# One product per batch for the projection, with the bias rows stacked under the weights

### Which function is being tuned?

```python
# x: (16, 64, 250) f32; D = 128 features; H = 125 tokens of each parity
x_sp = depthwise_conv3(x, conv_w) + conv_b              # 64 channels
x_mixed = einsum('btc,dc->btd', x_sp^T, lin_w) + lin_b + emb.mean(axis=0)
h = layernorm(x_mixed) * ln_g + ln_b
n = layernorm(h); Q, K, V = n@k0, n@k1, n@k2
A = softmax(Q K^T / 8); A[row c0] = 0                   # c0 from batch 0
h = h + A V
h = h + tril(W2) gelu(tril(W1) layernorm(h) + b1) + b2
```

### Which lines change?

- The bias is no product of its own. For each batch `mix` holds 64 rows of centred weights and 64 rows of centred bias (64 times the bias plus the embedding rows), and the moving data `xc` are one tensor per parity, with the 64 channels of the batch and 64 rows of 1/64. A batch is two products of 128 columns, `start=True`. For that the third tap is an operation of its own for each batch, on 64 partitions, and GpSimd fills the rows of 1/64.
- The bfloat16 split of the bias row on GpSimd and the copy of that row on ScalarE go. VectorE now builds the bias rows and centres half of them.
- The product of query and key weights is centred on VectorE (a sum, a subtraction) ahead of one product, in the place of three products with copies between them.
- gamma, beta and b2 are spread over the partitions by a product of 128 rows (-1, and a zeroed tensor with the line in its first row), in the place of a product of one row.
- For batches 0 to 5 the epsilon goes into the square as a bias `delta`, and GpSimd has no addition there.
- TensorE has 8 warming products ahead, where it had 6, and three fillers; the lists of all engines are anew.

```diff
-                if k == 1:
-                    nc.tensor.matmul(dst, mean_w[:, 0:H], emb_c[:, :].unsqueeze(1).broadcast_to((128, 4, D)),
-                                     start=True, stop=True)
-                else:
...
-                    nc.tensor.matmul(dst, shares_b[:, :], cb_rows[:, :].unsqueeze(1).broadcast_to((128, 4, D)),
-                                     start=True, stop=True)
...
-                last = nc.tensor.matmul(dst, xc[:, k, :].rearrange("c (p a) -> c a p", a=2)[:, a, :], lin_blk[:, :],
-                                        start=False, stop=True, skip_group_check=True)
...
+                pe.wait_ge(conv_ready, 2 * k + 2 if k >= HB else b + 1)
+                for a in range(2):
+                    last = nc.tensor.matmul(x_tile(k, 2 * odd + a), xc[odd][:, k, :].rearrange("c (p a) -> c a p", a=2)[:, a, :],
+                                            mix[:, odd, :], start=True, stop=True)
+                last.then_inc(x_mm, 1)
...
+            def third_tap(b):
+                k, half = b // 2, slice(b % 2 * C, b % 2 * C + C)
                 dve.wait_ge(tap1_ready, k + 1)
...
+                nc.vector.scalar_tensor_tensor(xc[b % 2][half, k, :], x_all[half, k, 2:T + 2], taps[2][half, :], mid,
+                                               ALU.mult, ALU.add).then_inc(conv_ready, 1)
...
+                pe.wait_ge(landed_rows, 16)
+                pe.wait_ge(neg_ones_ready, 1)
+                nc.tensor.matmul(bank_nt[0:H, 0:3 * D], neg_ones[:, :], line[:, :], start=True, stop=True).then_inc(line_mm, 1)
...
+            def qk_product():
+                pe.wait_ge(qk_centred, 1)
+                nc.tensor.matmul(bank_s[1][:, 0:D], qk_c[:, 0, :], qk_c[:, 1, :], start=True, stop=True).then_inc(qk_mm, 1)
```

VectorE's list up to the first batch's moments, anew:

```diff
+            own_tap()
+            centre_odd_lin()
             second_tap(0)
+            high_bias()
+            low_bias()
             third_tap(0)
+            low_mean()
+            third_tap(1)
+            centre_low()
             second_tap(1)
-            third_tap(1)
+            qk_mean()
+            third_tap(2)
+            third_tap(3)
             second_tap(2)
+            qk_centre()
+            third_tap(4)
             scale_x(0)
+            third_tap(5)
+            scale_x(1)
             head_beta(0)
+            head_beta(1)
             moments_1(0)
+            moments_1(1)
             gather_1(0)
```

TensorE's list, its head anew:

```diff
-            keep_warm(6)
-            spread_constants()
-            project_first(0)
-            bias_row()
-            project_first(1)
+            keep_warm(8)
+            spread_line()
+            project(0)
+            project(1)
+            project(2)
+            project(3)
+            project(4)
+            project(5)
+            fill()
+            wv_centre()
             qk_product()
...
+            fill()
+            fill()
+            project(6)
             turn_n1(0)
-            project_half(3, 0)
+            project(7)
             queries(0)
```

More of the change, by code:

```diff
@@ L72, in audio_tower @@
         tok_w = sb("tok_w", [128, 2 * D + 4])
-        lin_t = tok_w[:, 0:D]
+        lin = tok_w[:, 0:D]
         taps = [tok_w[:, D + i:D + i + 1] for i in range(3)]
         conv_b = tok_w[:, D + 3:D + 4]
[L76 to L86, removed]
+        emb_low, bias_high = tok_w[0:C, D + 4:], tok_w[C:, D + 4:]
+        swapped = sb("swapped", [128, D])
+        emb_high, bias_low = swapped[C:, :], swapped[0:C, :]
+        bias_rows = sb("bias_rows", [128, D])
+        line = sb("line", [128, 3 * D])
+        junk = sb("junk", [128, D])
+        neg_mean = sb("neg_mean", [128, 1])
+        rows_mean = sb("rows_mean", [128, 1])
+        low_sum = sb("low_sum", [128, 1])
+        mix = sb("mix", [128, 2, D])
         warm_l = sb("warm_l", [128, 128], BF16)
@@ L111, in audio_tower @@
         tap_a = [sb(f"tap_a{k}", [128, T]) for k in range(4)]
-        xc = sb("xc", [128, NP, T])
+        xc = [sb(f"xc{p}", [128, NP, T]) for p in range(2)]
         h_all = sb("h_all", [H, NB, 2, D])
@@ new lines, in audio_tower @@
+        tri_ready, warm_ready, shares_first, delta_ready, shares_filled, mean_ready, even_lin, odd_lin = (
+            sem(n) for n in ("tri_ready", "warm_ready", "shares_first", "delta_ready", "shares_filled", "mean_ready",
+                             "even_lin", "odd_lin"))
+        high_rows, high_mean, even_rows, low_rows, low_summed, odd_rows = (
+            sem(n) for n in ("high_rows", "high_mean", "even_rows", "low_rows", "low_summed", "odd_rows"))
+        qk_summed, qk_centred, qk_mm, qk_ready, wv_mm, wv_ready, w1_mm, w1_ready = (
+            sem(n) for n in ("qk_summed", "qk_centred", "qk_mm", "qk_ready", "wv_mm", "wv_ready", "w1_mm", "w1_ready"))
@@ L210, in _ @@
             sp.dma_start(x_all[:, 1, 1:T + 1], x_pairs[1]).then_inc(landed_x[1], 16)
+            sp.wait_ge(line_zeroed, 1)
+            sp.dma_start(line[0:1, :], rows).then_inc(landed_rows, 16)
             sp.dma_start(w_sb[:, 0:3 * D], weights[:, 0:3 * D]).then_inc(landed_w, 16)
@@ L228, in _, with head_root_x @@
         def _(pool):
[L229 to L233, removed]
+            def head_root_x(turn, first, count, batches):
+                cols = slice(first, first + count)
                 pool.wait_ge(roots_consts, 2)
-                pool.tensor_tensor(ve_head[:, cols], mv_head[:, cols, 1], eps[:, 0:count], ALU.add).then_inc(ve_x_ready, 1)
-                pool.wait_ge(ve_x_ready, turn)
-                pool.tensor_tensor(root_head[:, cols], ve_head[:, cols], neg_half[:, 0:count], ALU.pow)\
+                pool.wait_ge(xvar_ready, batches)
+                pool.tensor_tensor(root_head[:, cols], mv_head[:, cols, 1], neg_half[:, 0:count], ALU.pow)\
                     .then_inc(root_x_ready, 1)
@@ L257, in shared_root, with second_root @@
                     .then_inc(root_ready, 1)
-            def second_root(first, count):
+            def second_root(n, first, count):
                 cols = slice(first, first + count)
@@ L336, in _ @@
             head_root_1(3)
+            add_eps(3)
             shared_root(0)
+            mask(1)
             add_beta(3)
+            add_eps(4)
             shared_root(1)
             add_beta(4)
+            add_b2(0)
+            add_eps(5)
             shared_root(2)
             add_beta(5)
-            add_b2(0)
+            add_eps(6)
             shared_root(3)
-            add_b2(1)
[L346 to L350, removed]
+            add_beta(6)
+            add_eps(7)
+            shared_root(4)
+            add_beta(7)
+            second_root(1, 0, 8)
+            shared_root(5)
+            add_b2(1)
             add_b2(2)
             add_b2(3)
-            shared_root(5)
             add_b2(4)
-            second_root(8, 8)
-            second_root(16, 8)
+            second_root(2, 8, 8)
+            second_root(3, 16, 8)
+            second_root(4, 24, 4)
+            second_root(5, 28, 2)
             add_b2(5)
-            second_root(24, 4)
-            second_root(28, 2)
-            second_root(30, 2)
             add_b2(6)
             add_b2(7)
+            second_root(6, 30, 2)
             add_b2(8)
@@ L365, in _, with fill @@
         def _(pe):
+            def fill():
+                keep_warm(1)
             def keep_warm(count):
@@ L602, in _ @@
             attend(0)
+            turn_a(1)
             scores(3)
-            turn_a(1)
+            project(10)
             queries(4)
+            values(4)
+            project(11)
             turn_n1(5)
-            values(4)
             turn_a(2)
@@ L617, in _ @@
             queries(6)
+            turn_n1(7)
             values(6)
             attend(3)
-            turn_n1(7)
+            turn_a(4)
+            queries(7)
+            values(7)
             scores(6)
-            queries(7)
-            turn_a(4)
-            values(7)
-            project_bias(6)
             turn_n1(8)
-            project_half(6, 0)
+            project(12)
+            project(13)
             attend(4)
-            project_half(6, 1)
+            turn_a(5)
+            queries(8)
+            turn_n1(9)
             scores(7)
-            queries(8)
-            project_bias(7)
-            turn_a(5)
             values(8)
-            project_half(7, 0)
-            turn_n1(9)
+            attend(5)
+            project(14)
+            project(15)
             turn_a(6)
+            queries(9)
+            turn_n1(10)
+            values(9)
             scores(8)
-            attend(5)
-            queries(9)
-            values(9)
-            turn_n1(10)
-            project_half(7, 1)
-            w1_centre()
-            turn_a(7)
-            scores(9)
-            attend(6)
-            queries(10)
-            values(10)
-            turn_n1(11)
-            turn_a(8)
-            attend(7)
-            scores(10)
+            attend(6)
+            turn_a(7)
+            queries(10)
+            turn_n1(11)
+            scores(9)
```

(210 more changed lines are left out.)

373 lines of the change are left out of this document (139 added, 234 removed).

### Where does the old version spend its time?

The page is one execution under the profiler, slowest core; times in us unless marked ns, Lnnn a source line. Parts: engine busy times, 40 slices in busy tenths (PEclk is TensorE's granted clock), DMA queues, the critical chain, the costliest instruction groups (busy, mean ns, idle before and its releaser), DMA issues.

```text
span 93.2 us, 2018 instructions
## 1 busy us (share of the span) xinstructions
PE 86.9 (93%) x568; PEld 74.3 (80%) x568; DVE 73.5 (79%) x291; ACT 70.7 (76%) x220; POOL 47.6 (51%) x70
## 2 busy tenths in 40 slices
PE   4999789999999999999999999999999999999920
PEld 1356667898999999999999999989996978877820
DVE  4338899996999799599998899699995595887530
ACT  2798699998999999799888938898649965526500
POOL 7108988657564454639529984542009204229200
PEclk9999999999999999999999999999999999999999
DMA  1891000000000000000000000000000003067353
GB/s 16 227 329 67 0 0 0 7 0 0 7 0 0 0 0 4 7 0 0 4 0 0 4 0 7 0 0 0 0 0 0 7 0 110 25 194 217 100 155 88
DMA packets 3845, 3.67 MB, mean 39 GB/s; under 512 B 425, under 2 KB 3834, under 8 KB 3834
## 3 DMA queue, kind: packets, MB, share of 16 engines
q1 hardware_dynamic: 3482, 3.23, 12.3%
q10 hardware_dynamic: 352, 0.30, 1.1%
HBM read 1.49 MB, written 2.05 MB: 38 GB/s over the span
## 4 chain that ended last, share of the span: by engine, by line
PE 81%; DVE 4%; POOL 3%; ACT 3%; DMA 3%; issue 1%; DVEq 0%; POOLq 0%
PE bank_o L520 15%; PE bank_s L495 15%; PE bank_at L507 8%; PE bank_pv L471 7%; PE bank_s L556 7%; PE bank_pv L480 7%; PE bank_nt L546 4%; PE bank_x L393 4%; PE bank_x L534 4%; PE bank_nt L460 4%; PE bank_pv L546 3%; DMA tok_w<-tok_dram 3%; POOL root_head L237 2%; PE bank_o L393 1%; PE bank_x L386 1%
## 5 line engine op out<-in xcount | busy, mean ns | idle before, releaser
L520 PE MATMUL bank_o<-pv,at_sb 125*125 125x129 f32 x128 | 16.8, 273 | 0.0
L263 POOL TENSOR_TENSOR root<-mv,neg_half 125x8 f32<-125x8 f32 (+2 forms) x6 | 7.7, 1281 | 16.9 <-DVE mv L1089 16.9
L520 PEld LDWEIGHTS bank_o<-pv,at_sb 125*125 125x125 f32 x128 | 15.7, 187 | 0.6 <-issue 0.5
L495 PE MATMUL bank_s<-n1t,pv 128*125 128x250 f32 x64 | 16.1, 374 | 0.0
L813 ACT ACTIVATE a<-bank_s,neg_max 125x250 f32<-125x250 f32 x32 | 13.3, 477 | 2.3 <-DVE neg_max L1065 2.3
L821 ACT ACTIVATE at_sb<-bank_at 125x500 f32<-125x500 f32 x16 | 9.5, 595 | 3.2 <-PE bank_at L507 2.7
L495 PEld LDWEIGHTS bank_s<-n1t,pv 128*125 128x125 f32 x64 | 10.8, 187 | 0.8
L287 POOL TENSOR_TENSOR h_all<-h_all,rows_sb 125x512 f32<-125x512 f32 x6 | 7.7, 1275 | 6.7 <-DVE h_all L1036 6.7
L293 POOL TENSOR_TENSOR hb_all<-h_all,rows_sb 125x512 f32<-125x512 f32 (+1 forms) x9 | 10.4, 1174 | 1.0 <-DVE h_all L1076 1.0
L256 POOL TENSOR_TENSOR root_all<-mv_all,neg_half 125x8 f32<-125x8 f32 (+1 forms) x6 | 9.3, 1542 | 3.3 <-DVE mv_all L1060 3.2
L1065 DVE TENSOR_REDUCE neg_max<-bank_s 125x2 f32<-125x500 f32 x16 | 10.7, 666 | 0.1
(11 more groups left out here) (142 smaller groups left out, 186.8 us busy)
## 6 DMA issues: line engine op xcount, KB each, us to landing
out_dram<-hb_all SPq DMA_DIRECT2D x7, 224.0 KB
x_all<-x_dram SPq DMA_DIRECT2D x8, 125.0 KB, 3.2
w_sb<-weights_dram SPq DMA_DIRECT2D x1, 192.0 KB, 3.9
out_dram<-hb_all SPq DMA_DIRECT2D x6, 26.0 KB
tok_w<-tok_dram ACTq DMA_DIRECT2D x1, 130.0 KB, 2.9
w_sb<-weights_dram SPq DMA_DIRECT2D x1, 128.5 KB, 3.4
out_dram<-hb_all ACTq DMA_DIRECT2D x1, 112.0 KB
out_dram<-hb_all SPq DMA_DIRECT2D x1, 112.0 KB
```

The costliest lines, as they stand in the source:

```text
L495: last = nc.tensor.matmul(s_ps[b % 2][:, a, :], p_sb(b)[:, a * H:(a + 1) * H], n1t[b % 2][:, :], start=True, stop=True)
L520: last = nc.tensor.matmul(o_ps[:, a, 0:DV], at_sb[:, c, a * H:(a + 1) * H], v_sb(b, c), start=(c == 0), stop=(c == 1))
```

### What were the times without the change?

| | |
|---|---|
| three runs | 94.65, 98.89, 98.14 us |
| profiled execution | 94.91 us, span of the core 93.2 us |
| TensorE granted clock | 1.00 throughout |
| busy share of the span | TensorE 93%, VectorE 79%, ScalarE 76%, GpSimd 51% |
| chain that ended last | TensorE 81% of the span |
| TensorE busy, 0 to 12.49 us | 10.79 us |
| TensorE busy, 20 to 80 us | 60.00 of 60 us |

### Did it help?

Change in run time: +3.2%.

| | before | after |
|---|---|---|
| executions compared | 94.64 us, median of six | 97.19 to 98.23 us |
| ratio | | 1.032 (1.029 to 1.035) |
| profiled execution | 94.91 us, span 93.2 us | 97.44 us, span 95.7 us |
| first scaling on VectorE starts | 8.27 us | 11.10 us |
| first transpose on TensorE starts | 12.49 us | 16.15 us |

The change made the kernel 3.2% slower. One thing is needed to read the numbers: the kernel before takes about 94.6 us in some executions (6 of 20 here) and 98.0 to 99.4 us in the others, for a reason that stays open, so that over 20 executions of each its median, 98.68 us, even lies above that of the changed kernel, 97.72 us; the ratio and all that follows go by its executions near 94.6 us and by the 17 of the changed kernel from 97.19 to 98.23 us.

A forecast was written before the change was run, and what follows sets the result against it. The head was taken as bound by latency through ScalarE, VectorE and GpSimd, with TensorE full from about 13 us; 94.9 + 0.6 (later fourth transpose) + 0.2 (fuller VectorE) = 95.7 us, range 93.2 to 98.6 us.

The forecast's parts named there:

- the sum of VectorE's head: VectorE from 3.7 us: added operations near 0.4 us each, first scaling at about 9.4 us instead of 8.27 us.
- The added steps ahead of the first scaling: In VectorE's head: bias rows, query-key sum and centring, two third taps a pair, near 0.4 us each; first transpose near 14.3 us.
- What is won back behind the first transpose: In the head: first transpose near 14.3 us, fourth about 22.1 us, only 0.6 us later than before.
- No gain behind the fourth transpose: On TensorE behind the fourth turned batch: projection left is 2.65 us before, 2.58 us after, so nothing gained.
- The two tenths: In the middle: VectorE's fuller list may cost some tenths more, entered in the sum as 0.2 us.
- The other side: In the head: batches follow without gaps, TensorE's saved 2 us count, end at 93.0 us; faster by over 2% had 0.23.
- TensorE's saved 2 us: In the head: TensorE work saved by the change, 2 us, counting only if batches follow each other without gaps.

### Why was the prediction wrong?

The prediction took 95.7 us as likeliest: the 94.9 us of the profiled execution and 0.8 us of loss, which is a gain beside the median of 98.14 us known then. It gave slower by over 2% a chance of 0.28. Measured was 3.2% slower, 97.2 to 98.2 us beside 94.64. The sum had the right sign and a quarter of the size: one term of it was missing, and another was too small.

- **Main cause, missed: VectorE's first two operations wait for GpSimd's fills.** The change has GpSimd fill 3,500 elements a partition with 1/64, 3,250 of them from 2.59 to 5.70 us, while VectorE does its first two operations on data, both in the form with one tensor and scalars (`tensor_scalar`). Beside the fills these took 1.16 and 0.91 us; with the four larger fills held back 0.41 and 0.29 us. The step that failed is the sum of VectorE's head, which took each operation at about 0.4 us "by the neighbouring rows": those rows came from a kernel in which GpSimd was idle between 2.8 and 7.1 us, where these operations lie, and the fills were not priced at all. With the fills held back, first scaling, first transpose and last sum were each 1.14 us earlier, and the time was 96.4 us. With the fills in place and only the form of the two operations changed to one with two tensors, they took 0.48 and 0.29 us, first scaling and last sum were 1.07 us earlier, and the time was 96.2 us. That is the largest single part, 1.14 of the 2.21 us by which the last sum is late.
- **The added steps ahead of the first scaling, seen and nearly right.** The prediction said that the bias rows, the centring on VectorE and the third taps cut in two would put the first scaling at 9.4 us and the first transpose at 14.3 us. Without that wait (the fills held back) they came at 9.96 and 15.01 us, so that the head up to there was taken 0.6 to 0.7 us too cheap. Of that 0.16 us is the transfer of the weights, which landed later than it was taken (3.86 us in the place of 3.7), and a tap of 64 partitions costs what one of 128 does (0.47 us). Leaving out the bias rows made the first scaling 0.89 us earlier, and leaving out the centring of the query and key weights another 0.24 us. With both out and the fills held back the last sum was 1.03 us earlier again, at 89.33 us, beside 89.29 before the change. The first transpose was still 1.42 us later than before the change (13.91 beside 12.49 us); the third taps cut in two and the new order of the lists remain in that kernel, and no run tells them apart.
- **What is won back behind the first transpose, right.** The prediction had 7.8 us from the first transpose to the fourth; it was 7.46 us, beside 8.96 before. This is where the projection done early and the cheaper pairs pay.
- **No gain behind the fourth transpose, right.** It said that the projection left there costs the same (2.65 and 2.58 us). From the fourth transpose to the last sum the kernels took 67.84 and 67.89 us. The two tenths that VectorE's fuller list was to cost in the middle didn't show. What is left behind the start of the last sum was 3.9 us before and 4.2 us after, but also 3.9 us in the changed kernel with the stall and the added steps gone, and 4.5 us with the fills held back: it scatters, and no run ties it to the change.
- **The other side, which had 93.0 us with TensorE's saved 2 us counted.** TensorE still idled in the head of the changed kernel, 1.49 us ahead of its first projection and 0.91 us ahead of the first transpose, so that work taken from it there didn't shorten the head. Even with the stall and both groups of added steps gone, the kernel took 95.5 us (94.9 to 96.2).
- **The halved clock, a rival that falls for this kernel.** TensorE's granted clock was 0.54 from 9.5 to 13.2 us. With the fills held back the clock was full there, and yet the shift was 1.14 us at the first scaling and the same at the last sum; and the one execution of the changed kernel whose clock was 1.00 throughout took 97.38 us, as the others did.

In a sum: of the 2.21 us at the last sum, holding the fills back took away 1.14 us and leaving out the added steps another 1.03 us, which leaves 0.04 us; these are marks of one execution each. In whole times it closes less well. The executions compared have medians of 97.57 us for the changed kernel, 96.40 with the fills held back, 95.49 with the added steps out too, and 94.64 before the change: 1.2, 0.9, and 0.85 us that no run explains. The last step compares two chips: where the kernel without the added steps was timed, the kernel before took 98.5 to 99.3 us in all seven executions.

### What carries over to other kernels?

When a change gives work to an engine that looks idle, look at what it runs beside. Here a fill on GpSimd held up VectorE's `tensor_scalar` on SBUF, but neither its operations with two tensors nor its sum over one (0.27 us beside a fill and without), and in a head in which VectorE's list has no slack the whole wait went through to the end. Either hold the fills back behind those operations, or give the operation a second tensor input (0.48 us in the place of 1.16). Durations read from a trace hold for what ran beside them there; where the change alters the neighbour, they have to be read anew.

### What did the runs show of the hardware?

- VectorE's wait for GpSimd can outlast one fill. In the kernel before with the fills added, the tap of 0.41 us took 1.83 us and ended 0.15 us behind the last fill. In the changed kernel it ended at 4.83 us, near the start of the last fill (4.63 us), and the operation after it was then held to 5.77 us, 0.07 us behind that fill's end. GpSimd lost little: its five fills took 3.11 us in the changed kernel, and 2.97 us where VectorE's two operations had the form with two tensors.
- The granted clock fell to 0.54 in the head of the changed kernel and to 0.50 in that of the kernel before with the fills added, behind idle times of TensorE of 1.49 and 1.21 us ahead of the first projection, and it stayed full with the fills held back and an idle of 1.00 us there. With the bias left out too it fell to 0.57 from 15 to 19 us, though the idle of 1.31 us ahead of the first transpose was as long with the fills held back alone, where the clock stayed full: the idle time just before doesn't settle it. Some 4 us near half clock cost nothing in the changed kernel and 1.5 us with the bias left out; that TensorE set the pace in the one and not in the other is the reading that fits, and no run tested it alone.
